# Swin window attention: where a chunk's values are made, and when ScalarE copies them

**Trace summary.** The page is one execution under the profiler, slowest core; times in us unless marked ns, Lnnn a source line. Parts: engine busy times, 40 slices in busy tenths (PEclk is TensorE's granted clock), DMA queues, the critical chain, the costliest instruction groups (busy, mean ns, idle before and its releaser), DMA issues. The chain is left out here.

```text
span 2358.3 us, 43945 instructions
## 1 busy us (share of the span) xinstructions
PE 1993.5 (85%) x15732; PEld 956.3 (41%) x15732; DVE 1707.0 (72%) x3403; ACT 1395.2 (59%) x2323; POOL 1314.3 (56%) x678
## 2 busy tenths in 40 slices
PE   3248999979379998878589999999999996999997
PEld 0034555534235554434333343334334333444443
DVE  4567999966669999666676766776776674578774
ACT  1155776757447666546566667666666664666564
POOL 4746666622556665622466555555555655466565
PEclk7559999989579999889599999999999998899999
DMA  1000000000000000000200000000000000000000
GB/s 27 4 0 2 0 0 0 0 4 1 4 2 0 0 0 0 1 4 14 55 1 1 1 1 1 1 1 1 1 1 1 1 1 14 5 9 9 12 9 16
DMA packets 8629, 12.07 MB, mean 5 GB/s; under 512 B 4071, under 2 KB 6172, under 8 KB 8252
## 3 DMA queue, kind: packets, MB, share of 16 engines
q1 hardware_dynamic: 8508, 10.48, 1.7%
HBM read 4.05 MB, written 3.21 MB: 3 GB/s over the span
## 5 line engine op out<-in xcount | busy, mean ns | idle before, releaser
L1323 POOL TENSOR_TENSOR store<-store,spread 128x896 f32<-128x896 f32 x224 | 460.2, 2091 | 325.1 <-ACT spread L1358 315.9
L547 POOL TENSOR_TENSOR kbd<-ksb,heads 64x3136 f32<-64x3136 f32 x70 | 387.6, 5538 | 219.5 <-ACT ksb L634 219.5
L1420 DVE TENSOR_TENSOR running<-bank,running 128x448 f32<-128x448 f32 x392 | 240.7, 624 | 159.3 <-ACT store L1336 118.1
L246 POOL TENSOR_TENSOR stat<-stat,neghalf 112x8 f32<-112x8 f32 x98 | 164.4, 1678 | 251.5 <-DVE stat L227 247.5
L1342 ACT ACTIVATE store<-store 128x896 f32<-128x896 f32 x224 | 216.9, 970 | 51.3 <-POOL store L1323 51.2
L1336 ACT COPY store<-bank 128x448 f32<-128x448 f32 x224 | 120.4, 537 | 189.0 <-PE bank L1171 139.6
L584 PE MATMUL bank<-kbd,qwin 113*64 113x392 f32 x1072 | 222.5, 520 | 2.4 <-DVE P L699 2.1
L693 DVE TENSOR_REDUCE mx<-bank 128x8 f32<-128x392 f32 x268 | 150.3, 561 | 80.6 <-PE bank L584 80.2
L1171 PE MATMUL bank<-qp,kno 64*128 64x448 f32 x896 | 198.9, 562 | 10.6 <-DVE qp L1448 4.5
L1171 PE MATMUL bank<-qp,kno_late 64*128 64x448 f32 x896 | 197.8, 560 | 7.5 <-DVE qp L1448 3.6
L1236 PE MATMUL bank<-store,vst 128*64 128x448 f32 x896 | 200.9, 548 | 0.0
(11 more groups left out here) (187 smaller groups left out, 3781.3 us busy)
## 6 DMA issues: line engine op xcount, KB each, us to landing
out<-xr SPq DMA_DIRECT2D x28, 112.0 KB
kno<-kno SPq DMA_DIRECT2D x2, 784.0 KB, 7.3
kno_late<-kno_late SPq DMA_DIRECT2D x2, 784.0 KB, 7.2
px<-in_x SPq DMA_DIRECT2D x4, 196.0 KB
ew<-in_ew SPq DMA_DIRECT2D x3, 256.0 KB, 3.8
biasT<-in_ext SPq DMA_DIRECT2D x1, 704.0 KB
qwin<-in_ident SPq DMA_DIRECT2D x32, 9.4 KB
w<-in_w SPq DMA_DIRECT2D x6, 64.0 KB, 2.2
```

Source lines behind the costliest of these rows:

```text
L246: e.tensor_tensor(stat[:, 1, :], stat[:, 2, :], neghalf[:], ALU.pow).then_inc(on["rstd_ready"].sem, 1)
L547: e.tensor_tensor(kbd[0:C, k], ksb[:, :, 0:WN].unsqueeze(2).broadcast_to([C, NW, NH, WN]), heads[:].unsqueeze(1).unsqueeze(3).broadcast_to ...
L1323: e.tensor_tensor(kept(U, k), kept(U, k), spread[:].unsqueeze(1).broadcast_to([128, 2, HALF]), ALU.add).then_inc(on["stored_shifted"].sem, 1)
L1420: last = e.tensor_tensor(running[:, half], M[:, half, 0:HALF], running[:, half], ALU.max)
```

**Timings so far.**

- median of 3 runs: 2363.81 us (2362.35 to 2365.25)
- the profiled execution: 2360.11 us, its span 2358.3 us
- VectorE's first and last score shift in window attention: at 186.6 and 1003.8 us
- TensorE busy, 340 to 360 us: 19.00 of 20 us
- VectorE busy, 340 to 360 us: 18.19 of 20 us
- ScalarE busy, 340 to 360 us: 14.24 of 20 us
- GpSimd busy, 340 to 360 us: 13.76 of 20 us
- granted TensorE clock, 340 to 360 us: 1.00 of full speed

**Computes.**

```python
qkv = (xw @ p['qkv_w'].T + p['qkv_b']).reshape(B_, N, 3, NH, HD).transpose(2, 0, 3, 1, 4)
q, k, v = (qkv[0], qkv[1], qkv[2])
attn = jnp.einsum('bhnd,bhmd->bhnm', q * SCALE, k)
attn = attn + p['rpb'][rpi].transpose(2, 0, 1)[None]
...
attn = jax.nn.softmax(attn, axis=-1)
o = jnp.einsum('bhnm,bhmd->bhnd', attn, v).transpose(0, 2, 1, 3).reshape(B_, N, C)
```

**Patch.** TensorE makes the values of chunk n+2 after the first two pairs of chunk n are weighted, not after all four. ScalarE copies the values of chunk n+1 after it has copied the second pair's transposes, ahead of the queries of chunk n+2 and of the next exponentials. The computation is the same.

```diff
@@ TensorE, main
                                     scores(n + 1, g + 1, 1 - k)
                                     weighted(n, g, k)
                                     weighted(n, g + 1, k)
-                                head_values(*then)
+                                    if g == 0:
+                                        head_values(*then)
                             loop_chunks(e, head, main)
@@ ScalarE, main
                                 evacuate(n, 0)
                                 exponentials(n, 3, k)
                                 evacuate(n, 1)
+                                values(n + 1, 1 - k)
                                 queries(*then)
                                 exponentials(n + 1, 0, 1 - k)
-                                values(n + 1, 1 - k)
                                 evacuate(n, 2)
```

**Estimate beforehand.** VectorE was taken to set the pace, waiting 0.56 us per chunk for TensorE's scores; 64 waits make 36 us, some 33 us go: 2363.8 - 33 = 2331 us, 2325 to 2346 in 8 of 10 cases.

**Outcome.** Run time went down by 1.6%.

The changed kernel takes 2325.78 us (median of 4 runs, 2323.82 to 2326.06) against 2364.53 us before (4 runs), a ratio of 0.9835 with a 95% interval of 0.9818 to 0.9852. That is 38.75 us less; by the interval, 35 to 43 us.

The account below looks back on a forecast made before the run.

Parts of the forecast that it names:

- VectorE paces the window attention and can't gain more than its wait: Middle of window attention: VectorE idles 0.56 us once per 9.17 us chunk, awaiting TensorE's scores; without it about 8.61 us.
- The first scores come 0.6 to 0.9 us earlier: TensorE, next chunk's first scores: values leave the stretch, fourth pair's transposes slip some 0.5 us, half of it absorbed.
- the 1.15 us of the prediction: TensorE's making of the values, taken out of the stretch between the fourth pair's division and the next first scores.
- The copies of the values, put ahead of queries and exponentials, empty the bank just in time, and the delay of the exponentials stays within their slack: ScalarE: 0.73 us of copies end as TensorE finishes weighting; queries and exponentials slip 0.2 to 0.7 us, slack some 0.2.
- The feared way to slower: Late copies of values hold TensorE, delayed exponentials hold VectorE's sums: 0.2 us a chunk, 13 us, 2377 us; slower 0.06.
- 33 us go, from 0.56 us a chunk: VectorE's steady waits before first maxima: 64 x 0.56 = 36 us of 80.2 us idle; some 33 us of kernel time go.

**Why the prediction was right, and one term of it too small.**

The main cause of the outcome: before, once per chunk, VectorE waited for the first scores of the next chunk at the end of a stretch of TensorE's work, and the 1.08 us in which TensorE makes the values stood in that stretch. The change takes them out, the wait vanishes, and a chunk takes 8.53 us in place of 9.17. This is shown by two comparisons. With only ScalarE's copies moved, the time stayed (2363.0 us, ratio 0.9992, 0.9982 to 1.0003), and with the values moved on TensorE as well, the same work in another order, it was 2325.8 us. With half of the values left out and nothing moved, the chunk fell by 0.47 us for 0.46 us less in the stretch (2336.9 us against 2365.6). A third run fits but proves less: with the values made a second time at the old place on top of the change, the wait came back (0.75 us) and the kernel took 2376.4 us, but TensorE was then recorded busy for all of a stretch of 160 us, so the added work alone could explain it.

Point by point:

- *VectorE paces the window attention and can't gain more than its wait.* This held, with the wait's size put right in the last point. After the change VectorE has no recorded wait in a steady chunk and is busy 19.66 of 20 us; the first scores stand ready 0.31 us early. That 0.31 us is the part of the shorter stretch that brings nothing. The Trainium skill, page "Perfetto Trace Analysis", section "Optimization Strategy", advises to find the gaps on the engine that one optimizes for and the semaphore that each waits on. This trace agrees: the repeated gap of 0.56 us, and what ended it, told more than TensorE's busy share, which was higher than VectorE's (19.00 against 18.19 of 20 us).
- *The first scores come 0.6 to 0.9 us earlier.* They came 0.64 + 0.31 = 0.95 us earlier against VectorE's list, just over that range: 1.08 us taken out (the 1.15 us of the prediction is the length of the row; the next work started 1.08 us behind its start), and 0.13 us given back, as the transposes now stand behind the values (the third and fourth pair are weighted 4.64 us after a chunk's first maxima, where it was 4.50).
- *The copies of the values, put ahead of queries and exponentials, empty the bank just in time, and the delay of the exponentials stays within their slack.* This held, though the slack was larger than the 0.2 us that was put on it. TensorE's matmuls waited at most 0.2 us for the copies. Against VectorE's first maxima the queries came 0.7 us later and the exponentials less than 0.1 us; before, the exponentials ended 0.54 us ahead of VectorE's sums, and after, 0.46 us (332.36 and 332.82 us). With only TensorE's part of the change the copies came after the exponentials; TensorE stood 1.58 us before the values, a chunk took 10.06 us and the kernel 2468.7 us. So the early copy gains nothing alone, yet the move is a loss without it. The feared way to slower, copies that come late, is what this run shows, at a far higher price than the 2377 us that was named; the change avoids it by moving ScalarE's copies too.
- *33 us go, from 0.56 us a chunk.* This is the step that was off in size. The saving was 0.635 us a chunk, and the kernel lost 38.75 us (35 to 43). The prediction took the recorded idle time as the cost of the wait. But where VectorE waits for nothing, an instruction starts 0.08 to 0.09 us before the recorded end of the one ahead of it (the division's row ends at 338.82 us, the maxima start at 338.74); a wait costs that overlap as well: 0.56 + 0.08 = 0.64. With the 58 chunks of the two long stretches that is 36.9 us in the traces. The Trainium skill, page "VectorE: DVE Perf Modes", section "The DRAIN you can't avoid", says: "A next op that is not held starts earlier". The rows agree, with 0.08 us. The count was off too, and hid part of this: of the 64 waits before, three are the starts of the stretches at 15.3 us each, so 61 were steady, and 61 x 0.56 = 34 us; the prediction has 64 x 0.56 = 36 us and then 33 us without a step between them. At 0.64 us the 61 waits come to 39 us. The measured time lies in the range that was given, but only 0.8 us from its lower end: the range's width took up the error of this term.

**What to carry to other kernels.**

When the pacing engine waits once per turn of a loop, list the work of the other engine between the event that releases it and the wait, and look for work there that nothing in the next turn needs yet: it can go to where that engine is idle. Here the gain was the wait (0.64 us a chunk), not the length of the work moved (1.08 us). Look at what the moved work itself needs (here an empty PSUM bank) and move that with it; the values moved without ScalarE's copies lost 4%. Read a wait's cost from start to start of the waiting engine's instructions, with and without the wait, not from its idle time.

**What the runs showed of the hardware that was not expected.**

With only TensorE's part of the change (2468.7 us against 2365.6 before), the granted clock fell again and again in the middle of the window attention. Busy times of some stretches of that kernel (TensorE first; the granted clock is the third column from the end):

```profile
320.00:330.00 10.00, 8.32 (x138) 4.87 (x131) 8.42 (x21) 6.36 (x13) 6.01 (x2) 1.00 0.00 0
330.00:334.00 4.00, 4.00 (x56) 2.00 (x48) 3.93 (x11) 3.35 (x7) 1.68 (x1) 1.00 0.00 0
334.00:337.00 3.00, 1.29 (x52) 1.13 (x47) 2.96 (x8) 1.60 (x4) 3.00 (x1) 0.94 0.00 0
337.00:341.00 4.00, 4.00 (x30) 2.80 (x28) 0.77 (x3) 1.61 (x3) 1.32 (x2) 0.50 0.00 0
341.00:344.00 3.00, 3.00 (x39) 1.37 (x36) 2.62 (x6) 0.20 (x1) 0.00 (x0) 0.59 0.00 0
344.00:347.00 3.00, 3.00 (x18) 1.34 (x16) 2.23 (x6) 2.95 (x7) 1.47 (x1) 1.00 0.00 0
```

TensorE was idle once a chunk, for 1.7 us before the values, at 1.00 (2.4 GHz) for some chunks in a row; then, behind such an idle time, 0.50 (1.2 GHz) was granted, from 337 to 341 us and for most of the next 3 us (0.59), while TensorE worked without a break, and 1.00 came back after that. Behind the next idle time it fell once more (0.51 from 350.2 to 353.2 us). Each such pair of falls made one chunk 13.05 us and the next 11.63 us in place of 10.06, that is 4.6 us; eight pairs lie in the two long stretches, 36 us. The 61 steady chunks, at 10.06 us in place of 9.17, make 54 us, and the first two chunks of the three stretches 12 us more. Together that is 102 us in the traces; the medians differ by 103 us, the two profiled executions by 112 us. In the kernel before, where the matmuls' recorded idle times were 0.5 us as a rule and 0.8 us at the longest, the clock stood at 1.00 from 200 to 460 us, and in the kernel after (0.2 us at the longest) from 200 to 450 us. No run varied the idle time alone, so it is not shown that its length makes the clock fall.
